# Who makes the wall tiles of a masked attention kernel: VectorE, or GpSimd as the loads land

**Trace summary.** The page is one execution under the profiler, slowest core; times in us unless marked ns, Lnnn a source line. Parts: engine busy times, 40 slices in busy tenths (PEclk is TensorE's granted clock), DMA queues, the critical chain, the costliest instruction groups (busy, mean ns, idle before and its releaser), DMA issues.

```text
span 76.5 us, 779 instructions; the slowest of 8 cores (73.4 to 76.5 us)
## 1 busy us (share of the span) xinstructions
PE 60.0 (78%) x214; PEld 20.5 (27%) x214; DVE 59.0 (77%) x131; ACT 38.6 (50%) x74; POOL 4.7 (6%) x14
## 2 busy tenths in 40 slices
PE   3999999588473999989999989939689689992000
PEld 1334232233041232422434424211133133212000
DVE  2027994919999999989994693999999999705970
ACT  0500000883307945479988069346694377912740
POOL 4003960000000000000000000000000000000000
PEclk9999999999995557999999999999999999999985
DMA  0799979999999998996000000000000000000001
GB/s 0 160 187 191 176 109 141 154 139 168 176 175 169 171 180 146 178 161 128 0 0 0 0 4 0 0 0 0 0 0 0 0 0 9 0 0 0 0 4 69
DMA packets 2037, 5.73 MB, mean 75 GB/s; under 512 B 304, under 2 KB 688, under 8 KB 1904
## 3 DMA queue, kind: packets, MB, share of 16 engines
q0 software_dynamic: 1008, 4.19, 35.7%
q1 hardware_dynamic: 944, 1.34, 7.8%
q10 hardware_dynamic: 80, 0.13, 0.7%
HBM read 9.73 MB, written 0.13 MB: 129 GB/s over the span
## 4 chain that ended last, share of the span: by engine, by line
PE 39%; DVE 26%; DMA 20%; issue 6%; ACT 4%; SPq 1%; DVEq 0%; ACTq 0%
PE numer L619 26%; DMA adj<-adj_t 13%; PE absent L577 8%; DMA ent<-ent_rows 7%; DVE z L394 7%; DVE m_wall L309 6%; ACT prob L491 3%; DVE ent_part L376 2%; DVE m_row L301 2%; DVE thermo L284 2%; DVE acc L329 1%; DVE h L425 1%; DVE stats L437 1%; PE lev L592 1%; ACT low_row L469 1%
## 5 line engine op out<-in xcount | busy, mean ns | idle before, releaser
L619 PE MATMUL numer<-prob,ent 128*65 128x512 f32 x64 | 33.1, 633 | 4.5 <-ACT prob L491 4.3
L491 ACT ACTIVATE prob<-z,s_bias 128x512 f32<-128x512 f32 x32 | 22.4, 722 | 14.4 <-DVE z L394 14.3
L394 DVE SCALAR_TENSOR_TENSOR z<-s1p,s_kink,m_wall 128x512 f32<-128x512 f32 x32 | 22.8, 745 | 0.3
L619 PEld LDWEIGHTS numer<-prob,ent 128*65 128x65 f32 x64 | 8.0, 144 | 20.1 <-ACT prob L491 14.6
L456 ACT ACTIVATE thermo<-steps_row,s_next 128x128 bf16<-128x128 bf16 x20 | 7.0, 391 | 10.7 <-DVE s_next L358 10.7
L309 DVE TENSOR_TENSOR m_wall<-m_row,wall 128x1024 bf16<-128x1024 bf16 (+1 forms) x13 | 10.5, 807 | 0.1
L577 PE MATMUL absent<-wall,thermo 128*128 128x512 bf16 x32 | 9.0, 411 | 0.6 <-DVE wall L289 0.6
L525 PE MATMUL numer<-ones_bf 128*128 128x512 bf16 x16 | 6.7, 544 | 1.2 <-DVE eps L267 1.2
L289 DVE TENSOR_SCALAR wall<-adj 128x2048 bf16<-128x2048 bf16 (+1 forms) x7 | 5.3, 762 | 1.6 <-DMA adj<-adj_t 1.6
L577 PEld LDWEIGHTS absent<-wall,thermo 128*128 128x128 bf16 x32 | 3.0, 103 | 6.4 <-DVE wall L289 2.1
L259 POOL DMA_DIRECT2D adj<-adj_t x7 | 3.9, 571 | 5.3 <-DMA ent<-ent_rows 5.3
(11 more groups left out here) (86 smaller groups left out, 45.7 us busy)
## 6 DMA issues: line engine op xcount, KB each, us to landing
adj<-adj_t POOLq DMA_DIRECT2D x6, 512.0 KB, 14.4
adj<-adj_t POOLq DMA_DIRECT2D x1, 1024.0 KB, 21.9
ent<-ent_rows SPq DMA_DIRECT2D x2, 325.0 KB, 5.8
ent<-ent_rows SPq DMA_DIRECT2D x1, 260.0 KB, 4.1
ent<-ent_rows SPq DMA_DIRECT2D x1, 130.0 KB, 6.1
xt<-x_t ACTq DMA_DIRECT2D x1, 128.0 KB, 3.2
xr<-x_rows SPq DMA_DIRECT2D x1, 128.0 KB, 10.1
out<-y_out SPq DMA_DIRECT2D x1, 128.0 KB, 1.7
```

The lines of the kernel that those rows point to most:

```text
L394: nc.vector.scalar_tensor_tensor(out=z[:, t % ZR, :], in0=s1p[:, :], scalar=s2_kink[:, t:t + 1], in1=m_wall[:, t % YR, :], op0=ALU.max, op ...
L491: nc.scalar.activation(prob[:, t, :], z[:, t % ZR, :], ACT.Exp, bias=s2_bias[:, t:t + 1]).then_inc(prob_made, 1)
L619: mm = nc.tensor.matmul(numer[g % 2][0:FE, :], ent[:, t, :], prob[:, t, :], start=t == START[g], stop=t == START[g + 1] - 1)
```

**Timings so far.**

| what | before |
|---|---|
| time, median of 2 runs | 78.85 us (78.41 to 79.28) |
| the profiled execution's own time | 78.32 us |
| its span on core 1, the slowest | 76.5 us (all cores 73.4 to 76.5) |
| TensorE busy | 60.0 us (78%) |
| VectorE busy | 59.0 us (77%) |
| ScalarE busy | 38.6 us (50%) |
| GpSimd busy | 4.7 us (6%) |
| wall operations, VectorE | 7, 5.3 us |

**Reference program.**

```python
def _L0_gnn_ref(item_embs, entity_embs, adj, W, a):
    Wh = item_embs @ W
    We = entity_embs @ W
    scores = (Wh @ a1)[:, None] + (We @ a2)[None, :]
    e = jnp.where(scores > 0, scores, ALPHA * scores)
    e = jnp.where(adj > 0, e, NEG_BIG)
    attention = jax.nn.softmax(e, axis=1)
    h_prime = attention @ entity_embs + item_embs
    return jax.nn.elu(h_prime)
x = _layernorm(x + _L0_gnn_ref(x, entity_embs, adj, W, a), axis=-1)
```

**Modification.** GpSimd makes the walls of all loads from the third on, each as soon as its load has landed, with the same operation VectorE used. VectorE keeps the first two. The load of eight tiles is split into two of four, which gets count slots of its own. Whoever reads a wall of the later loads waits on the new semaphore.

```diff
@@ -19,9 +19,9 @@
 WHOLE = 1.5 * 2.0 ** 23
 
 GROUPS = (4, 4, 8, 16)
-LOADS = (4, 4, 4, 4, 8, 4, 4)
+LOADS = (4, 4, 4, 4, 4, 4, 4, 4)
 PIECES = (8, 10, 10, 4)
-WALL_SLOT = (-1, -1, 1, 3, 7, 9, 11)
+WALL_SLOT = (-1, -1, 1, 3, 6, 7, 9, 11)
 LEV_SLOT = (0, 0, 5, 13)
 MAX_SLOT = (0, 3, 8, 16)
 REACH_SLOT = (-1, -1, 0, 11)
@@ -35,6 +35,7 @@
 TAKE_AFTER = 8
 CHUNKS = (2, 2, 2, 2, 2, 2, 4, 2, 2, 4, 4, 2, 2)
 LAG = 1
+WALLS_BY_DVE = 2
 WARM = (5, 3, 2, 3, 1, 2)
 
 
@@ -192,6 +193,7 @@
         ent_sum_made = sem("ent_sum_made")
 
         walls_made = sem("walls_made")
+        walls_by_pool = sem("walls_by_pool")
         reach_mm = sem("reach_mm")
         reach_made = sem("reach_made")
         counted = sem("counted")
@@ -257,6 +259,10 @@
                 if v == 1:
                     pool.wait_ge(ent_loaded[1], 16)
                 pool.dma_start(tile_of(adj, LOAD_AT[v], LOADS[v]), tile_of(adj_t, LOAD_AT[v], LOADS[v])).then_inc(adj_loaded[v], 16)
+            for v in range(WALLS_BY_DVE, NL):
+                pool.wait_ge(adj_loaded[v], 16)
+                nc.gpsimd.tensor_scalar(tile_of(wall, LOAD_AT[v], LOADS[v]), tile_of(adj, LOAD_AT[v], LOADS[v]), 0.0, WALL,
+                                        ALU.is_le, ALU.mult).then_inc(walls_by_pool, 1)
 
         @block.vector
         def _(dve):
@@ -305,7 +311,10 @@
                 at, n = CHUNK_AT[k], CHUNKS[k]
                 g = GROUP_OF[at]
                 dve.wait_ge(m_made, g + 1)
-                dve.wait_ge(walls_made, LOAD_OF[at + n - 1] + 1)
+                if LOAD_OF[at + n - 1] < WALLS_BY_DVE:
+                    dve.wait_ge(walls_made, LOAD_OF[at + n - 1] + 1)
+                else:
+                    dve.wait_ge(walls_by_pool, LOAD_OF[at + n - 1] - WALLS_BY_DVE + 1)
                 nc.vector.tensor_tensor(m_wall[:, at % YR:at % YR + n, :], m_row[:, g % 2, :].unsqueeze(1).to_broadcast([P, n, N_I]),
                                         tile_of(wall, at, n).rearrange("p (n i) -> p n i", i=N_I),
                                         ALU.add).then_inc(m_wall_made, 1)
@@ -396,7 +405,6 @@
                                                op0=ALU.max, op1=ALU.subtract).then_inc(z_made, 1)
                 for v in range(NL):
                     if WALL_SLOT[v] == t:
-                        build_walls(v)
                         if v in LAST_LOAD[2:]:
                             total_reach(LAST_LOAD.index(v))
                 if t == 5:
@@ -569,7 +577,10 @@
 
             def count_levels(v):
                 g = GROUP_OF[LOAD_AT[v]]
-                pe.wait_ge(walls_made, v + 1)
+                if v < WALLS_BY_DVE:
+                    pe.wait_ge(walls_made, v + 1)
+                else:
+                    pe.wait_ge(walls_by_pool, v - WALLS_BY_DVE + 1)
                 if g >= 1 and LOAD_AT[v] == START[g]:
                     pe.wait_ge(reached_made, g)
                 for n in range(LOAD_AT[v], LOAD_AT[v + 1]):
```

**Estimate beforehand.** From 24.3 to 47.5 us TensorE was taken to hold the chain of waits, with VectorE a follower and GpSimd keeping up with the loads. Sum: 78.85 - 0.2 = 78.7 us, range 77.4 to 81.5.

**Outcome.** Run time went up by 29.2%.

The changed kernel takes 101.68 us (median of 11 runs, 100.71 to 102.74); the kernel before takes 78.46 us (median of 10). The ratio is 1.2921, 95% interval 1.2857 to 1.2984; in some runs the cores of one die are slower, and every ratio here leaves such runs out, so it isn't quite the quotient of the medians. The profiled execution of the changed kernel took 100.71 us, and its slowest core has a span of 98.8 us, 22.3 us more than the 76.5 us of before.

What follows compares the result with a forecast made beforehand.

Steps and rivals of the forecast that it cites:

- the size of one GpSimd wall: On GpSimd, 2048 elements: about 3 us, scaled from its affine select (0.29 us for 128), 4.6 with nothing fixed.
- the slowest outcome that had a price: GpSimd walls of 4.6 us each end at 48.1 us, last count 4.8 us late, kernel about 83.5 us.
- The strongest way to be slower: One GpSimd wall takes 4.6 us, the last ends at 48.1, TensorE's last count starts 4.8 us late: about 83.5 us.
- VectorE's relief: 4.0 us of walls leave VectorE between 24.3 and 47.5 us; none stands on the chain, 0.2 us allowed for TensorE's gaps.
- the smaller danger: GpSimd's memory traffic slows VectorE's bf16 operations, but has 4.0 us of relief to eat up first.

**Why the prediction was wrong.**

**The cause.** The change made the kernel 23 us slower because a wall of four tiles, compare and multiply on 2048 bf16 elements, takes GpSimd 7.08 us, 10 times VectorE's 0.69. The loads land about every 3.1 us (with a faster form of the same operation, six walls that each waited for their load started from 20.15 to 35.67 us), so the six walls run back to back and the last is done at 63.4 us; in the kernel before, TensorE began the count that needs it at 43.35 us. On the slowest core that lateness is 20.1 of the 22.3 us of span; the other 2.2 are TensorE working at a mean granted clock of 0.63 instead of 1.00 after its waits. On a core where that clock stayed at 1.00 the lateness, 23.3 us, is the whole. With the wall written as multiply and add (1.9 us for one), the same change took 78.71 us.

**The step that failed** is the size of one GpSimd wall. The forecast took about 3 us, scaled from GpSimd's affine select (0.29 us for 128 elements), with 4.6 us as the bound if nothing is fixed. It measured 7.08 us. That the time grows with the elements was sound (1024 took 3.64 us), but the operation it started from was another one. On this engine 2048 elements took from 1.89 us (copy) to 7.08 us (compare and multiply), so an affine select can neither price a compare with a multiply nor bound it. So the slowest outcome that had a price was 83.5 us, and the range ended at 81.5.

**What followed from it held.** The forecast said that six walls fit while one takes under 3.8 us, and that the last ends at 20.5 us plus six of them. With 7.16 us from start to start that gives 63.5 us; it was 63.4. The strongest way to be slower that it named, a wall of 4.6 us and so a late last count, is what happened, with 7.1 in place of 4.6 us. It left out the clock: after its waits TensorE lost a further 2.2 us on the slowest core.

**VectorE's relief gained nothing,** as forecast, on the ground (read from the chain of waits of before) that TensorE holds the chain between 24 and 47 us. With the walls as multiply and add, where 4.0 us of walls had left VectorE and none came late, the kernel took 1.3 to 3.0% more than the one before, not less. The forecast allowed a gain of 0.2 us. What those 1 to 2.3 us are was not isolated; VectorE's stalls (2.6 to 5.5 us in the m_walls, by core, one of them of 0.6 us before the first z) are a candidate that was only argued. No run took walls off VectorE without having GpSimd work beside it, so the ground itself was not tested alone.

**The stalls of VectorE** were named as the smaller danger and undervalued as such. They are large: m_wall went from 10.5 to 20.6 us, and with GpSimd's walls merely repeated into an unread buffer, while VectorE made all of its own, the kernel took 106.99 us. In the change itself they were hidden behind GpSimd's chain. Its six operations took 7082 or 7083 ns each and ran without a wait, whatever VectorE did. With only the last three walls on GpSimd VectorE stalled for 12.6 us, more than the 11.6 of the change, and the kernel took 89.68 us, 12 less. And with all six on GpSimd but in a shorter form (a compare alone) the last wall came at 52.85 us, as it did with the three (52.91), and the kernel took 89.44 us.

**What to carry to other kernels.**

Before work moves to GpSimd, time that very form there: the same walls took 7.08 us as compare and multiply and 1.9 us as multiply and add, and no row of another operation told which. Then ask whether one operation fits into the spacing of the loads that feed it (3.1 us here), since past that the backlog grows with every load and lands on the last consumer whole. And count what it does to VectorE: of the operations seen here those with two SBUF inputs and the fast bf16 ones with one stood still beside GpSimd, while z, with one input in PSUM, ran free.

**What the runs showed of the hardware.**

- On GpSimd, 128 x 2048 bf16: copy 1.89 us, multiply and add 1.9 to 2.14, add of two inputs 3.85, multiply alone 5.61, compare alone 5.4 to 5.8, compare and multiply 7.08. A second arithmetic step made one form faster (5.61 to 2.14 us) and another slower (5.7 to 7.08).
- A VectorE operation with two SBUF inputs issued early in GpSimd's compare and multiply (7.08 us) began 4.36 us after the start of it, three times in one kernel; beside a compare alone (5.36 us) it began 3.49 us in, beside the compare and multiply on half the elements (3.64 us) 0.91 us in. A VectorE wall began only 0.13 to 0.15 us before GpSimd's end. Why the first kind comes free earlier was not tried.
- GpSimd repeating walls for nobody cost 28 us, more than the 23 us of everybody waiting for it, and the stalls of VectorE's operations beside it add up to that: 28.3 us.
- After a wait of 3.97 us TensorE did the same work in 7.18 us at a mean granted clock of 0.63; on another core, after 1.36 us, in 4.63 us at 1.00.
